# Four edits to a one-core graph network kernel: nine-row edge product, order of the weights, one copy for the high part, scaling first

## What was changed

1. Attributes: the three rows and the weights `wl_s` are each split once into high and low parts, and written to scratch as nine rows (high, high, low against high, low, high). Each GIN block loads nine rows, ScalarE copies them to fp32r, and TensorE does one fp32r product of nine rows.
2. Outset: loads in the order w1, b1, w2, b2, the rest, with a semaphore for each part. VectorE splits w1, then the first x, then the other weights; its memsets come after these.
3. Dense split layers: ScalarE computes tanh once in float32 and copies both halves to the high part with one instruction, behind a wait for its own tanh.
4. Chebyshev steps: `scale` of the next block comes first in the step. `inside` looks at any of `in`, `mm` and `back` instead of the first piece.

```diff
-        yield [*(sums + products if ph == L5 else products + sums), ("load_late", ph, s + 1), ("load_res", ph, s - 1),
-               ("scale", ph, s + 1), ("gather", ph, s + 3), ("agg_split", ph, s)]
+        yield [("scale", ph, s + 1), *(sums + products if ph == L5 else products + sums), ("load_late", ph, s + 1), ("load_res", ph, s - 1),
+               ("gather", ph, s + 3), ("agg_split", ph, s)]
...
-        yield [("mm", ph, s - 1, 0), ("new", ph, s - 1, 0), ("load_late", ph, s + 1), ("store_state", ph, s - 1)]
+        yield [("mm", ph, s - 1, 0), ("new", ph, s - 1, 0), ("attr", ph, s + 1), ("load_late", ph, s + 1),
+               ("store_state", ph, s - 1)]
...
-            inside = part[0][2] in range(BLOCKS)
+            inside = any(p[0] in ("in", "mm", "back") and p[2] in range(BLOCKS) for p in part)
...
+    prep[PREP_COLUMNS + 1, 4], prep[PREP_COLUMNS + 2, 4], prep[PREP_COLUMNS + 3, 4] = ["attr"], ["split_attr"], ["store_attr"]
...
-    plan = [("split_x", 0, 0), ("split_x", 0, 1)]
+    plan = [("split_x", 0, 0), ("split_x", 0, 1), ("prep", "weights")]
...
-            pe.wait_ge(weights_in, 176)
-            pe.wait_ge(weights_split, 4)
+            pe.wait_ge(weights_split, 1)
...
+                if (k, l, q) == (0, 1, 0):
+                    pe.wait_ge(w2_in, 48)
+                if (k, l, q) == (0, 2, 0):
+                    pe.wait_ge(weights_split, 4)
+                    pe.wait_ge(weights_in, 96)
...
-                    pe.wait_ge(attr_in[q], ATTR_AT[n])
+                    pe.wait_ge(attr_ready, n - G1 * BLOCKS + 1)
...
-                    pe.matmul(pa[:, :], wl_s[:, ph - G1, :], attr[q], start=True, stop=False)
+                    pe.matmul(pa[:, :], wl_t[:, ph - G1, :], attr[q], start=True, stop=False)
...
-            act.wait_ge(weights_in, 176)
+            act.wait_ge(w1_in, 32)
...
-                if l + 1 in DENSE_SPLIT:
-                    for i in range(2):
-                        act.activation(high[q][:, i, 0:c], mm[q][i][:, 0:c], ACT.Tanh, bias=bias[:, i:i + 1])
                 for i in range(2):
                     last = act.activation(h_t[q][:, i, 0:c], mm[q][i][:, 0:c], ACT.Tanh, bias=bias[:, i:i + 1])
+                if l + 1 in split_layers(k):
+                    last.then_inc(h_made, 1)
+                    act.wait_ge(h_made, low_count(k, l + 1, q))
+                    last = act.activation(high[q][:, :, 0:c], h_t[q][:, :, 0:c], ACT.Copy)
                 last.then_inc(h_ready, 1)
...
+            def attr_round(ph, b):
+
+                n = number(ph, b)
+                q = n % 2
+                if n == number(G1, 0):
+                    act.wait_ge(mm_done, 2 * number(L5, 0))
+                    act.wait_ge(wl_in, 16)
+                    act.activation(wl_t, wl_f, ACT.Copy)
+                act.wait_ge(attr_in[q], ATTR_AT[n])
+                wait(act, turned, n - 1)
+                act.activation(attr[q], attr_f[q], ACT.Copy).then_inc(attr_ready, 1)
...
-            for t in (*d_stats, *d_mean_var):
-                dve.memset(t[:, :, :], 1.0)
-            dve.memset(column_of_ones[:, :], 1.0)
-            dve.wait_ge(weights_in, 176)
...
+            dve.wait_ge(w1_in, 32)
+            split_weights(0, w1_s[:, 0, :], w1_hi[:, :], w1_lo[:, :])
```

More of the change, by code:

```diff
@@ L46 @@
 SPLIT = (L2, L3, L4)
-DENSE_SPLIT = (2, 3)
+SPLIT_FIRST, SPLIT_LATER = (2, 3), (2, 3)
 PLACE = 2.0 ** -14
@@ L285, in gnn_kernel @@
         src_dst_x = dram("src_dst_x", (EP, H))
+        attr_nine = dram("attr_nine", (9, EP))
+        wl_nine = dram("wl_nine", (9, 3, D))
         ident = sb("ident", [P, P])
@@ L369, in gnn_kernel @@
         own = [scaled[q][:, 0:2, :].rearrange("p a (b f) -> p (a b) f", f=D) for q in range(2)]
-        attr = [new[q][0:3, 1, :] for q in range(2)]
+        attr_f = [new[q][0:9, 1, :] for q in range(2)]
+        attr = [state_hi[q][0:9, 0, :] for q in range(2)]
+        wl_f = z_rows[0][0:9, 0:3, :]
+        wl_t = state_lo[0][0:9, 0, 0:3 * D].rearrange("r (l f) -> r l f", f=D)
         msg = [scaled[q][:, 2:4, :].rearrange("p a b -> p (a b)") for q in range(2)]
@@ L387, in gnn_kernel @@
         w2_rest = got[0][:, 0:2, :]
+        attr_in_rows = flat(scaled[0])[:COLS, 0:3 * SR].rearrange("t (r p) -> t r p", p=SR)
+        attr_high, attr_low = (t[0][:COLS, 0, 0:3 * SR].rearrange("t (r p) -> t r p", p=SR) for t in (state_hi, state_lo))
+        wl_high, wl_low = (t[0][0:3, 1, 0:3 * D].rearrange("r (l f) -> r l f", f=D) for t in (state_hi, state_lo))
         sort_dst, sort_place, sort_diff, sort_less = (
@@ L402, in gnn_kernel @@
         cb = mm[1][1]
-        weights_in = sem("weights_in")
+        w1_in, w2_in, weights_in = sem("w1_in"), sem("w2_in"), sem("weights_in")
         scratch_in, pads_set, pads_in = sem("scratch_in"), sem("pads_set"), sem("pads_in")
@@ L422, in gnn_kernel @@
         sort_rows_in, sort_cast, sort_stored = sem("sort_rows_in"), sem("sort_cast"), sem("sort_stored")
+        attr_rows_in, attr_split_high, attr_split = sem("attr_rows_in"), sem("attr_split_high"), sem("attr_split")
+        nine_out, wl_in, attr_ready = sem("nine_out"), sem("wl_in"), sem("attr_ready")
         weights_high, weights_split = sem("weights_high"), sem("weights_split")
@@ L426, in gnn_kernel @@
         x_high, x_split = sem("x_high"), sem("x_split")
-        layer_mm, h_ready, h_low = sem("layer_mm"), sem("h_ready"), sem("h_low")
+        layer_mm, h_made, h_ready, h_low = sem("layer_mm"), sem("h_made"), sem("h_ready"), sem("h_low")
         y_mm, z_ready, z_turned, z_evac, ln1_done = (
@@ L532, in slot_rows, with split_layers @@
             return table[base:base + EP, :].rearrange("(b j p) f -> b p j f", j=ST, p=SR)[b]
+        def split_layers(k):
+            return SPLIT_FIRST if k < FIRST else SPLIT_LATER
         def low_count(k, l, q):
-            return 2 * len(DENSE_SPLIT) * k + 2 * DENSE_SPLIT.index(l) + q + 1
+            before = len(SPLIT_FIRST) * min(k, FIRST) + len(SPLIT_LATER) * max(k - FIRST, 0)
+            return 2 * before + 2 * split_layers(k).index(l) + q + 1
         plan = whole_plan()
@@ L563, in _ @@
             load_x(0)
[L564 to L575, removed]
+            for done, tile, view in (
+                (w1_in, w1_s[:, :, :], w1.rearrange("(k p) n -> p k n", p=P)),
+                (w1_in, b1_s[:, :], b1.rearrange("(k p) -> p k", p=P)),
+                (w2_in, w2_s[:, :, :], w2.rearrange("(k p) n -> p k n", p=P)[:, 0:2, :]),
+                (w2_in, b2_s[:, :], b2.rearrange("(k p) -> p k", p=P)),
+                (w2_in, w2_rest, w2.rearrange("(k p) n -> p k n", p=P)[:, 2:4, :]),
+                (weights_in, w3_s[:, :, :], w3.rearrange("(k p) n -> p k n", p=P)),
+                (weights_in, wg_s[:, :, :], wg.rearrange("l p n -> p l n")),
+                (weights_in, wl_s[0:2, :, :], wl.rearrange("l p n -> p l n")),
+                (weights_in, wl_s[2:3, :, :], bl.rearrange("(a l) n -> a l n", a=1)),
+                (weights_in, b3_s[:, :], b3.rearrange("(k p) -> p k", p=P)),
+                (weights_in, bg_s[:, :], bg.rearrange("l p -> p l")),
             ):
                 with nc.allow_non_contiguous_dma(reason="a few hundred words of biases"):
-                    sp.dma_start(tile, view).then_inc(weights_in, 16)
+                    sp.dma_start(tile, view).then_inc(done, 16)
             def edges():
@@ L647, in prep @@
                         load_chunk(c + 1)
+                if what == "attr":
+                    sp.dma_start(attr_in_rows, attr_x.rearrange("r (t p) -> t r p", p=SR)).then_inc(attr_rows_in, 16)
+                if what == "store_attr":
+                    sp.wait_ge(attr_split, 2)
+                    for i, (rows, weights) in enumerate(((attr_high, wl_high), (attr_high, wl_low), (attr_low, wl_high))):
+                        at = slice(3 * i, 3 * i + 3)
+                        sp.dma_start(attr_nine[at, :].rearrange("r (t p) -> t r p", p=SR),
+                                     rows.bitcast(f32)).then_inc(nine_out, 16)
+                        sp.dma_start(wl_nine[at, :, :], weights.bitcast(f32)).then_inc(nine_out, 16)
                 if what == "store_x":
@@ L700, in load @@
                         sp.wait_ge(state_out[q], before(STATE_OUT_AT, n))
-                    sp.dma_start(attr[q], attr_x[:, :].rearrange(
+                        if b == 0:
+                            sp.wait_ge(nine_out, 96)
+                            sp.wait_ge(y_stored[0], 16 * PAIRS)
+                            sp.dma_start(wl_f, wl_nine).then_inc(wl_in, 16)
+                    else:
+                        sp.wait_ge(attr_ready, n - 1 - G1 * BLOCKS)
+                    sp.dma_start(attr_f[q], attr_nine.rearrange(
                         "r (b c) -> b r c", c=SB)[b]).then_inc(attr_in[q], 16)
@@ L952, in dense @@
                                        [x_hi[q][:, 0:c], x_hi[q][:, 0:c], x_lo[q][:, 0:c]], c)
-                elif l in DENSE_SPLIT:
+                elif l in split_layers(k):
```

(38 more changed lines are left out.)

## The computation

```python
def cheb_layer(h, W, b):                       # deg, dinv from dst
    agg = segment_sum((h * dinv[:, None])[src], dst, N)
    return concat([h, -(agg * dinv[:, None])], -1) @ W + b
h = tanh(cheb_layer(x, W1, b1))                # 128 -> 256
for _ in range(3):
    h = tanh(cheb_layer(h, W2, b2))            # 256 -> 256
x = layernorm(x + cheb_layer(h, W3, b3))       # 256 -> 128
h = x
for i in range(3):                             # GIN
    e = edge_attr @ Wl[i] + bl[i]
    agg = segment_sum(relu(h[src] + e), dst, N)
    h = leaky_relu((h + agg) @ W[i] + b[i], 0.01)
out = layernorm(x + h)
```

## Baseline

| | before |
|---|---|
| median of 3 runs | 3206.2 us (3203.61 to 3206.49) |
| the profiled execution | 3205.56 us, span 3203.7 us |
| TensorE busy | 2879.7 us (90%) |
| VectorE busy | 2020.9 us (63%) |
| ScalarE busy | 1890.1 us (59%) |
| GpSimd busy | 1399.3 us (44%) |
| high part, tanh of 512 columns (L1148) | 392 times, 682 ns each |
| copy of 1024 columns to fp32r (L1215) | 75 times, 1059 ns each |
| product of the attributes (L1094) | 150 records, 697 ns each |

### One profiled run, no edit

The page is one execution under the profiler, slowest core; times in us unless marked ns, Lnnn a source line. Parts: engine busy times, 40 slices in busy tenths (PEclk is TensorE's granted clock), DMA queues, the critical chain, the costliest instruction groups (busy, mean ns, idle before and its releaser), DMA issues. The chain is left out here.

```text
span 3203.7 us, 38998 instructions
## 1 busy us (share of the span) xinstructions
PE 2879.7 (90%) x11833; PEld 1891.1 (59%) x11833; DVE 2020.9 (63%) x5874; ACT 1890.1 (59%) x3346; POOL 1399.3 (44%) x1315
## 2 busy tenths in 40 slices
PE   7879999999999999989999998999676999998562
PEld 4446666666666656567777776777443555554231
DVE  3777777777777753356656664666587556677443
ACT  4445666666666667767766775777455455554222
POOL 0004777775773000034414442442452652764775
PEclk9989999999999999999999999999999999999776
DMA  2232222224554236546656674665675666785332
GB/s 67 70 89 65 72 64 70 66 81 137 159 159 124 70 110 215 184 146 222 220 171 192 207 223 146 198 218 188 198 230 163 178 210 190 230 248 176 103 96 66
DMA packets 460366, 482.04 MB, mean 150 GB/s; under 512 B 45056, under 2 KB 376915, under 8 KB 460154
## 3 DMA queue, kind: packets, MB, share of 16 engines
q1 hardware_dynamic: 412156, 387.39, 38.6%
q0 software_dynamic: 48000, 92.14, 10.7%
HBM read 250.25 MB, written 229.32 MB: 150 GB/s over the span
## 5 line engine op out<-in xcount | busy, mean ns | idle before, releaser
L794 POOL DMA_INDIRECT got<-h_tab,h_idx x400 | 419.5, 1049 | 1019.1 <-DMA h_tab<-new_rows 534.0
L1150 ACT ACTIVATE h_t<-mm,b_s 128x512 f32<-128x512 f32 x784 | 494.6, 687 | 143.1 <-PE mm L929 141.1
L929 PE MATMUL mm<-h_t,w_s 128*128 128x512 f32 x1176 | 541.9, 599 | 0.1
L1519 DVE TENSOR_TENSOR low<-h_t,high 128x1024 fp32r<-128x1024 f32 x196 | 239.0, 1220 | 386.8 <-ACT h_t L1150 386.8
L1148 ACT ACTIVATE high<-mm,b_s 128x512 fp32r<-128x512 f32 x392 | 247.2, 682 | 215.0 <-PE mm L929 214.9
L929 PEld LDWEIGHTS mm<-h_t,w_s 128*128 128x128 f32 x1176 | 218.4, 194 | 228.0 <-issue 223.8
L929 PE MATMUL mm<-high,w_hi 128*128 128x512 f32 (+1 forms) x784 | 345.2, 440 | 0.1
L929 PE MATMUL mm<-high,w_lo 128*128 128x512 f32 (+1 forms) x784 | 307.8, 393 | 0.0
L794 POOL DMA_INDIRECT got<-g_tab,g_idx x200 | 223.6, 1118 | 155.9 <-DMA g_tab<-new_rows 83.0
L1527 DVE SCALAR_TENSOR_TENSOR y_t<-y_t 128x512 f32<-128x512 f32 x294 | 200.2, 683 | 103.8 <-ACT y_t L1163 103.0
L1547 DVE TENSOR_TENSOR_SCAN agg<-keep,agg,pa 128x512 f32<-128x512 bf16 x125 | 159.8, 1278 | 132.6 <-PE pb L919 132.3
(11 more groups left out here) (215 smaller groups left out, 6609.7 us busy)
## 6 DMA issues: line engine op xcount, KB each, us to landing
state_x<-new SPq DMA_DIRECT2D x100, 512.0 KB, 5.1
h_tab<-new_rows SPq DMA_DIRECT2D x100, 512.0 KB, 6.0
state<-state_x SPq DMA_DIRECT2D x100, 512.0 KB
g_tab<-new_rows SPq DMA_DIRECT2D x100, 256.0 KB, 4.6
x_t<-in_x_turned SPq DMA_DIRECT2D x97, 256.0 KB, 4.2
y_tab<-z_rows SPq DMA_DIRECT2D x97, 256.0 KB, 2.4
y_in<-y_tab SPq DMA_DIRECT2D x79, 256.0 KB, 3.7
out_x<-y_in SPq DMA_DIRECT2D x79, 256.0 KB, 2.5
```

Source lines behind the costliest of these rows:

```text
L794: pool.indirect_dma_start(out=to, out_offset=None, in_=table, in_offset=bass.IndirectOffsetOnAxis(ap=index, axis=0)).then_inc(done, 16)
L929: last = pe.matmul(to[:, 0:cols], w, m, start=begin and i == 0, stop=end and i == len(weights) - 1)
L1150: last = act.activation(h_t[q][:, i, 0:c], mm[q][i][:, 0:c], ACT.Tanh, bias=bias[:, i:i + 1])
L1519: dve.tensor_tensor(out=low[q][:, :, 0:c], in0=h_t[q][:, :, 0:c], in1=high[q][:, :, 0:c].bitcast(f32), op=ALU.subtract).then_inc(h_low, 1)
```

## Timing with the edit

Run time went down by 1.0%.

The changed kernel takes 3173.9 us (median of 4 runs, 3170.1 to 3175.4), against 3206.3 us before (4 runs). The ratio is 0.9898, with a 95% interval of 0.9881 to 0.9915: it is 32.5 us faster. The forecast was 3159 us with a range of 3136 to 3184 us: the sign holds, the time lies inside the range, and 15 us of the expected 47 are missing.

What follows compares the result with a forecast made beforehand. The prediction took TensorE to bound nearly all of the program, except at the outset and from 2900 us on. Its terms, 6 us outset, 14 us scaling and 27 us attribute product, sum to 47 us, so 3159 us, range 3136 to 3184.

Steps and rivals of the forecast that it cites:

- Outset: Start of the program: TensorE's first product waits 14.4 us for the split of x; 6 us saved of 8.
- the sign: Whole kernel: the change makes it faster, chance 0.93; same 0.03, slower 0.04.
- Scaling first in L5: L5: most of the turns' 27.8 us of waits for scaled rows go, some return for the scan; 14 us saved.
- Nine-row product: Attribute products: one fp32r pass saves 0.63 us each, 31 us for about 50 before 2900 us; 27 us counted.
- The other 25 save little, as GpSimd is busy: Attribute products not run before 2900 us: little saved, as GpSimd is busy 38.9 of 50 us there.
- One copy for two tanh on ScalarE: Dense split layers: layer latency stays as it is; some 60 us of ScalarE freed off the path, gaining nothing.
- The strongest way to end slower: Hundred Chebyshev blocks and 196 split layers: TensorE delayed 0.3 us each, some 90 us against 47, giving 3250 us; slower 0.04.

## Afterwards

### Why the prediction was right in its sign and 15 us too high in its gain

The main cause of the measured 32.5 us is the attribute product. In the traces a float32 product of 512 columns, with two records, holds TensorE for 0.86 us, and an fp32r product, with one, for 0.23 us. For the product of the attributes itself the time to the start of the next product fell from 1.05 to 0.43 us (medians), and over all 75 TensorE is busy 50.3 us less. With the attributes put back to float32 the kernel took 3195.6 us instead of 3173.9 us: about 20 us by the ratios. With only the new outset and the nine-row product the gain was 22 us, which leaves the product 14 to 16 us. The scaling first brought 9 us, the outset 6 to 8 us.

Step by step:

- Outset, forecast 6 us, of 8 us by which the start moves: right. TensorE's first product starts 6.9 us earlier (7.5 instead of 14.4 us), and the first z, behind all five layers, 5.8 us earlier. VectorE's stall until 20.8 us takes the rest back, as forecast. The stretch to L1 is 8.1 us shorter.
- Scaling first in L5, forecast 14 us out of 27.8 us of waits for scaled rows, as some would return as waits for the scan: right mechanism, size too large. With the scaling put back alone the kernel was 9 us slower, as far as the trace can tell all between L5 and G1. The waits for scaled rows in that stretch fell from 25.9 to 3.2 us, but the waits for the scan doubled from 13.3 to 27.1 us. A turn waits for both; taking one away leaves the other.
- Nine-row product, forecast 27 us with "ScalarE gains 75 short copies, off the path": this is the step that failed. The traces gave 12.3 us in its place: G1 to G3 gained 16.6 us, and G3 gave 4.3 us back. The ScalarE copy of 0.61 us stood just ahead of the evacuation of the chain rows, for which TensorE then waited 18.4 us instead of 8.1 us in G1. With only that copy moved ahead of the product's evacuation, where ScalarE had been idle, the kernel took 3161.1 us (ratio 0.9866), G1 to G3 404.0 us and G3 270.2 us: from G1 to the end 27.8 us less than before. That is the size of the forecast term, in part by luck: half of what the move gave back is in G3, for which the forecast counted nothing, and that execution was the shortest of three. ScalarE is busy 60% of the span, and that average did not tell that in G1 its order of work sets when TensorE goes on.
- "The other 25 save little, as GpSimd is busy": GpSimd does bound G3, and it was not neutral. Its gathers went from 1070 to 1136 ns on average, 92 x 0.066 = 6 us more, while its scatters became 2.6 us shorter in all (100.0 to 97.4 us).
- One copy for two tanh on ScalarE, forecast nothing: between nothing and 5 us. Undone alone it cost 4 us, with overlapping intervals, so this is not settled.
- The strongest way to end slower was a delay of TensorE by 0.3 us in each of some 300 blocks and layers, through the scaling and the extra wait ahead of the copy. It did not occur: L1 to L5 became 5.2 us shorter.

The missing 15 us are thus, by the runs, about 10 us for the place of one 0.61 us copy, partly through ScalarE in G1 and partly through the gathers of G3, and 5 us for the scan that L5's turns wait for (14 forecast, 9 measured). The copy for two tanh brought perhaps 4 us that were not forecast. Each of these figures is uncertain by 7 to 8 us, so that they add up to the missing 15 us shows little.

### What to carry to other kernels

An operation added to an engine that is busy 60% of the time was free here only at a place in its order where the engine would have waited; look in the timeline for what the bottleneck engine waits for next, and put the new operation behind that or into a gap. When a wait that ends in one event is taken away, look up which other event the same instruction waits for before counting the whole wait as a gain. Where GpSimd issues gathers back to back and bounds a stage, a shift of VectorE's work by less than a microsecond can change the stage's time.

### What the runs showed of the hardware

In G3 a gather issued by GpSimd takes 0.94 to 0.98 us alone and about 1.9 us where it begins just inside a scan of VectorE. The timeline of G3, changed kernel:

```profile
3011.60 1.28 DVE L1617 TENSOR_TENSOR_SCAN agg<-keep,agg,scaled 128x512 f32<-128x512 bf16 x1 [3.73 <-ACT scaled L1215]
...
3011.74 1.90 POOL L829 DMA_INDIRECT got<-g_tab,g_idx  x1 [0.30 <-issue]
...
3013.94 0.94 POOL L829 DMA_INDIRECT got<-g_tab,g_idx  x1 [0.30 <-issue]
...
3016.17 1.28 DVE L1617 TENSOR_TENSOR_SCAN agg<-keep,agg,scaled 128x512 f32<-128x512 bf16 x1 [2.10 <-ACT scaled L1215]
3016.43 1.77 POOL L829 DMA_INDIRECT got<-g_tab,g_idx  x1 [0.30 <-issue]
```

With the attribute copy moved, the second scan of a pair of blocks meets the end of a gather instead of its beginning:

```profile
3003.55 0.95 POOL L829 DMA_INDIRECT got<-g_tab,g_idx  x1 [0.30 <-PE pa L1135]
3003.95 1.28 DVE L1617 TENSOR_TENSOR_SCAN agg<-keep,agg,scaled 128x512 f32<-128x512 bf16 x1 [1.53 <-ACT scaled L1215]
3004.80 1.19 POOL L829 DMA_INDIRECT got<-g_tab,g_idx  x1 [0.30 <-issue]
```

In all three pairs the gather ends 0.75 to 0.76 us after the scan does (3012.88 and 3013.64, 3017.45 and 3018.20, 3005.23 and 3005.99 us), while the gather begun before the scan keeps its 0.95 us. Of the last 84 gathers of G3, 18 take over 1.4 us in the changed kernel, 11 before, and 9 with the copy moved; every one of them overlaps a scan. The other experiments agree: with the copy in its place 17 or 18 such gathers and 276.4 to 278.8 us for G3, with the attributes put back 10 and 273.8 us. So where the scans fall among the gathers accounts for most of the 4.3 us that G3 lost (gathers 7.2 us more, one gather more among them, scatters 2.6 us less) and of the 7.2 us that it gained back (gathers 6.7 us less). The link is read from the traces; no run changed the scan by itself.

It is not the scan as such that does it: in these traces it goes by where its input lies. In the Chebyshev phases the same scan reads a PSUM bank (`pa` or `pb`), and a gather that begins inside it keeps its time (changed kernel, L5):

```profile
2274.17 1.25 DVE L1617 TENSOR_TENSOR_SCAN agg<-keep,agg,pb 128x512 f32<-128x512 bf16 x1
...
2274.84 0.95 POOL L829 DMA_INDIRECT got<-h_tab,h_idx  x1 [0.30 <-issue]
```

Over the whole trace of the changed kernel, 104 gathers begin 0.1 to 0.9 us after the start of a scan from PSUM, and all take 0.94 to 0.96 us; 53 begin so after the start of a scan of `scaled`, which lies in SBUF, and all take 1.17 us or more, 52 of them ending 0.75 us after the scan. The 104 are all gathers of `h_tab`; 31 gathers of `h_tab` that begin so inside a subtraction with both inputs in SBUF (`low`, `state_lo`, `agg_lo`) take 1.18 to 1.95 us, so it is not the table that makes the difference.

The Trainium skill (SBUF — State Buffer, "SBUF: two separate sides") says that VectorE and GpSimd share a pair of ports, which one instruction holds until it ends, and that a VectorE instruction with two inputs in SBUF takes it against a GpSimd operation that reads SBUF. The trace agrees, if a gather counts as such an operation: with the second input in PSUM no gather was longer, with it in SBUF all were.
